# The mixing stage in another order, with one sequence spread over more rounds

**Profiler page.** The page is one execution under the profiler, slowest core; times in us unless marked ns, Lnnn a source line. Parts: engine busy times, 40 slices in busy tenths (PEclk is TensorE's granted clock), DMA queues, the critical chain, the costliest instruction groups (busy, mean ns, idle before and its releaser), DMA issues. The chain is left out here.

```text
span 3956.8 us, 78473 instructions
## 1 busy us (share of the span) xinstructions
PE 3373.0 (85%) x23650; PEld 2375.8 (60%) x23650; DVE 2915.4 (74%) x7965; ACT 1948.1 (49%) x4364; POOL 1603.0 (41%) x2142
## 2 busy tenths in 40 slices
PE   1799999999999788888875987899999688888886
PEld 0566666666666344444445986788888355555554
DVE  3788888888888566667656992778544688888885
ACT  1444544444454466666642433121222577777774
POOL 0345445444544555555530001323332245545443
PEclk9999999999999999999987998899999688777777
DMA  9211111111111255555558996766765534444431
GB/s 217 60 56 56 58 57 56 57 58 56 56 58 56 66 148 152 153 148 153 151 147 226 293 304 204 161 162 165 177 154 132 173 127 149 150 145 150 148 125 43
DMA packets 743680, 514.96 MB, mean 130 GB/s; under 512 B 364168, under 2 KB 695072, under 8 KB 740384
## 3 DMA queue, kind: packets, MB, share of 16 engines
q1 hardware_dynamic: 729104, 481.19, 44.7%
q0 software_dynamic: 9600, 29.37, 2.2%
q10 hardware_dynamic: 4752, 1.50, 0.2%
HBM read 307.29 MB, written 221.38 MB: 134 GB/s over the span
## 5 line engine op out<-in xcount | busy, mean ns | idle before, releaser
L634 PE MATMUL banks<-wgu,f_xT 128*128 128x352 f32 x2048 | 643.3, 467 | 27.3 <-ACT f_xT L578 23.6
L634 PEld LDWEIGHTS banks<-wgu,f_xT 128*128 128x128 f32 x2048 | 380.6, 191 | 252.3 <-issue 60.3
L938 PE MATMUL banks<-p_xT,wqkv 128*128 128x512 f32 x768 | 386.3, 633 | 40.5 <-DVE p_y L795 27.4
L652 PE MATMUL banks<-wd,f_hT 128*128 128x256 f32 (+1 forms) x1536 | 377.5, 387 | 2.6 <-ACT f_hT L602 2.6
L1161 PE MATMUL banks<-l_win,l_band 128*64 128x64 f32 x4096 | 301.4, 335 | 74.2 <-DMA l_band<-bands_d 53.8
L1161 PEld LDWEIGHTS banks<-l_win,l_band 128*64 128x64 f32 x4096 | 299.3, 169 | 76.2 <-issue 74.1
L652 PEld LDWEIGHTS banks<-wd,f_hT 128*128 128x128 f32 (+1 forms) x1536 | 280.7, 189 | 98.7 <-issue 42.4
L793 DVE SCALAR_TENSOR_TENSOR p_y<-banks,taps,p_y 128x511 f32<-128x511 f32 x320 | 237.0, 741 | 133.0 <-ACT p_y L862 127.4
L607 ACT COPY f_dn<-banks 128x256 f32<-128x256 f32 x128 | 47.9, 374 | 516.9 <-PE banks L652 516.9
L1696 DVE BATCH_NORM_STATS2 m_bn<-m_X 128x6 f32<-128x64 f32 x2048 | 268.2, 210 | 22.3 <-DMA m_X<-loc_d 16.6
L938 PEld LDWEIGHTS banks<-p_xT,wqkv 128*128 128x128 f32 x768 | 138.8, 199 | 203.3 <-issue 139.7
(11 more groups left out here) (234 smaller groups left out, 7827.5 us busy)
## 6 DMA issues: line engine op xcount, KB each, us to landing
loc_d<-l_loc SPq DMA_DIRECT2D x16, 2048.0 KB, 12.8
s_qk<-qkT_d SPq DMA_DIRECT2D x64, 512.0 KB, 6.4
m_X<-loc_d SPq DMA_DIRECT2D x64, 512.0 KB, 6.7
bands_d<-taps_d SPq DMA_DIRECT2D x4, 4096.0 KB, 37.6
f_x<-in_hidden_states SPq DMA_DIRECT2D x128, 128.0 KB, 2.1
xnT_d<-f_xT SPq DMA_DIRECT2D x128, 128.0 KB, 1.8
f_keep<-in_hidden_states SPq DMA_DIRECT2D x128, 128.0 KB, 2.0
acc_d<-f_dn POOLq DMA_DIRECT2D x128, 128.0 KB, 2.1
```

Source lines behind the costliest of these rows:

```text
L634: ins = t.matmul(psum[2 + 2 * m + half][:, 0:GH], xT[:, b, 2 + k, :], c["wgu"][:, k, at:at + GH], start=k == 0, stop=k == 1)
L652: ins = t.matmul(psum[1][:, 0:D], hT[0:w, b, k, :], c["wd"][0:w, k, :], start=k == 0, stop=k == 5)
L938: ins = t.matmul(banks[:, p % 2, :], c["wqkv"][:, k, i // 2, (i % 2) * P:(i % 2 + 1) * P], xT[:, b, k, :], start=k == 0, stop=k == 1)
```

**Starting point.**

| | before |
|---|---|
| median of three runs | 3969.05 us (3949.42 to 3972.76) |
| profiled execution, its own time | 3958.33 us |
| profiled execution, its span | 3956.8 us |
| VectorE busy, whole span | 2915.4 us (74%) |
| TensorE matmul busy, whole span | 3373.0 us (85%) |
| ScalarE busy, whole span | 1948.1 us (49%) |
| first load of `X` in the mixing stage | at 3075.8 us |
| last head statistics of `X` | at 3881.7 us |

**Reference program.**

```python
stats = jnp.concatenate([head_stats(t) for t in (local_short, local_long, delta_out, v_direct)], -1)
gate_in = jnp.concatenate([hidden_states, stats], -1)
logits = (jax.nn.gelu(gate_in @ Wg1 + bg1, approximate=False) @ Wg2 + bg2) / jax.nn.softplus(logit_temp)
p = jax.nn.softmax(logits, -1)
p = jnp.clip(p, PROB_FLOOR, None)
p = p / p.sum(-1, keepdims=True)
...
o = pw[..., 0:1] * local_short + pw[..., 1:2] * local_long + pw[..., 2:3] * delta_out + pw[..., 3:4] * v_direct
res_gate = jax.nn.sigmoid(hidden_states @ Wres + bres)
static = jax.nn.sigmoid(conv_res_logit)
o = o + (static[None, None, :] * res_gate)[..., None] * local_short
og_stats = jnp.concatenate([head_stats(o), head_stats(v_direct)], -1)
og_in = jnp.concatenate([hidden_states, og_stats], -1)
og = jax.nn.sigmoid(jax.nn.gelu(og_in @ Wog1 + bog1, approximate=False) @ Wog2 + bog2)
o = o * og[:, :, :, None]
o = rmsnorm(o, norm_w)
return o.reshape(B, L, -1) @ Wo
```

**Change tried.** The lists of all engines in `mix` get another order and other lags; a sequence is finished on VectorE in round t+5 where it was t+3, and stored in round t+6. The statistics of the third path go to the next round, and the order of the paths is changed. `combine_rest` is split: the rest of the mixing follows `combine` directly, and `stats_out` holds the statistics of the result. `pr` gets two buffers, and `fo`, `ss`, `cs` and `o` four. TensorE's functions `hidden_stats` and `hidden2` are each cut in two or three parts. The sync engine's program is unrolled in full, and loads `xT` one round later. The arithmetic is the same.

```diff
-    SHORT, LONG, DELTA, VAL = range(4)
+    SHORT, LONG, VAL, DELTA = range(4)
+    WEIGHT = (0, 1, 3, 2)
+    BNS, ABS = (SHORT, LONG, VAL, DELTA), (VAL, DELTA, LONG, SHORT)
...
-            pipeline(sp, B, [(0, load), (4, load_acc), (5, store)], 4)
+            unrolled(B, [(0, load), (1, load_x), (4, load_acc), (6, store)], 4)
...
-            pipeline(pool, B, [(1, value_features), (0, static_gate), (0, moments_in), (2, scale_heads), (1, moments_out)], 4)
+            pipeline(pool, B, [(1, value_features), (0, static_gate), (2, moments_out), (0, moments_in), (3, scale_heads)], 4)
...
             def logits(n, b):
                 dve.wait_ge(Z["logits_ready"], n + 1)
+                past(dve, Z["exp_done"], n, 1)
...
-            def combine_rest(n, b):
-                ch = chains["e"]
-                add_path(n, b, DELTA, ch.link)
-                add_path(n, b, VAL, lambda ins: mark(dve, ins, Z["mixed"], n))
+                for k in (LONG, DELTA):
+                    add_path(n, b, k, ch.link)
+                add_path(n, b, VAL, lambda ins: ins.then_inc(Z["mixed"], 1))
                 ch.end()
+
+            def stats_out(n, b):
+                dve.wait_ge(Z["mixed"], n + 1)
                 past(dve, Z["oss_ready"], n, 1)
...
-            pipeline(dve, B, [(0, stats(0)), (2, features2), (0, stats(1)), (1, logits), (0, stats(2)), (0, stats(3)),
-                              (1, weights), (2, gate), (1, combine), (0, features), (1, combine_rest), (3, finish)], 4)
+            pipeline(dve, B, [(1, stats(DELTA)), (2, logits), (3, features2), (4, gate), (2, weights), (2, combine),
+                              (2, stats_out), (1, features), (0, stats(SHORT)), (0, stats(LONG)), (5, finish),
+                              (0, stats(VAL))], 4)
...
-            pipeline(act, B, [(3, take_of), (2, take_fo), (0, absolute(0)), (2, gelu2), (1, exp_logits), (2, exp_gate),
-                              (0, absolute(1)), (0, norms), (0, take_fe), (0, gelu), (1, absolute2), (1, norms2)], 4)
+            pipeline(act, B, [(3, take_fo), (0, absolute(VAL)), (2, absolute2), (1, take_fe), (2, norms2), (1, gelu),
+                              (3, gelu2), (0, absolute(DELTA)), (3, exp_gate), (1, exp_logits), (4, take_of),
+                              (0, absolute(LONG)), (0, absolute(SHORT)), (0, norms)], 4)
...
-            pipeline(pe, B, [(2, hidden2), (2, gate), (3, output), (0, hidden), (0, hidden_stats), (0, logit), (2, turn_of)], 4)
+            pipeline(pe, B, [(4, turn_of), (1, logit), (3, gate), (0, hidden), (2, turn_fo), (2, hidden2), (4, output),
+                             (2, hidden2_stats), (0, turn_fe), (0, hidden_stats)], 4)
```

More of the change, by code:

```diff
@@ L257, in constants @@
         for i, k in enumerate(STATS):
-            loads.append((wg1s[4 * i:4 * i + 4, :], a["Wg1"][D:D + 16, :].rearrange("(t k) n -> k t n", k=4)[k]))
+            of_k = a["Wg1"][D:D + 16, :].rearrange("(t k) n -> k t n", k=4)[k]
+            loads += [(wg1s[4 * i:4 * i + 2, :], of_k[0:2]), (wg1s[4 * i + 2:4 * i + 3, :], of_k[3:4]), (wg1s[4 * i + 3:4 * i + 4, :], of_k[2:3])]
             for t in range(2):
@@ L1570, in mix @@
         w1, w2 = sb("w1", [P, 6, 4 * TPS * H]), sb("w2", [P, 6, TPS * H])
-        fe, fo = sb("fe", [P, 2, 4, 4, TPS]), sb("fo", [P, 2, 8, TPS])
-        ss = sb("ss", [P, 2, TPS * H])
+        fe, fo = sb("fe", [P, 2, 4, 4, TPS]), sb("fo", [P, 4, 8, TPS])
+        ss = sb("ss", [P, 4, TPS * H])
         feT, foT = sb("feT", [16, L]), sb("foT", [8, L])
         g1, g2 = sb("g1", [P, 2, L]), sb("g2", [P, L])
-        lg, pr, mx, sm = sb("lg", [P, TPS, 4]), sb("pr", [P, TPS, 4]), sb("mx", [P, TPS]), sb("sm", [P, 3, TPS])
-        c0, cs = sb("c0", [P, TPS, H]), sb("cs", [P, 2, TPS, H])
-        o = sb("o", [P, 2, TPS, D])
+        lg, pr, mx, sm = sb("lg", [P, TPS, 4]), sb("pr", [P, 2, TPS, 4]), sb("mx", [P, TPS]), sb("sm", [P, 3, TPS])
+        c0, cs = sb("c0", [P, TPS, H]), sb("cs", [P, 4, TPS, H])
+        o = sb("o", [P, 4, TPS, D])
         ez, og, f1, f2 = sb("ez", [P, TPS]), sb("og", [P, 2, TPS]), sb("f1", [P, TPS, H]), sb("f2", [P, TPS, H])
@@ L1597, in load, with load_x @@
                 past(sp, Z["abs_ready"], n, 4, 16)
+                past(sp, Z["bn_done"], n, 4)
                 past(sp, Z["mixed"], n, 4)
+                hold(sp, Z["fence_sp"])
+                for k in (SHORT, LONG, VAL, DELTA):
+                    src = {VAL: tok["v"][n], DELTA: tok["delta"][n], LONG: loc_d[n, 0], SHORT: loc_d[n, 1]}[k]
+                    sp.dma_start(X[:, b, k, :, :], src).then_inc(X_in[b], 16)
+                sp.dma_start(br[:, b, :, :], tok["br"][n]).then_inc(br_in[b], 16)
+            def load_x(n, b):
                 past(sp, Z["hid2_ready"], n, 4)
                 hold(sp, Z["fence_sp"])
-                for k in (VAL, DELTA, LONG, SHORT):
-                    src = {VAL: tok["v"][n], DELTA: tok["delta"][n], LONG: loc_d[n, 0], SHORT: loc_d[n, 1]}[k]
-                    sp.dma_start(X[:, b, k, :, :], src).then_inc(X_in[b], 16)
                 sp.dma_start(xT[:, b, :, :], xnT_d[n]).then_inc(xT_in[b], 16)
-                sp.dma_start(br[:, b, :, :], tok["br"][n]).then_inc(br_in[b], 16)
             def load_acc(n, b):
@@ L1662, in value_features @@
                 pool.wait_ge(Z["fe_ready"], n + 1)
-                past(pool, Z["fo_turned"], n, 2)
+                past(pool, Z["fo_turned"], n, 4)
                 pool.sem_inc(Z["fence_pool"], 1)
-                g.tensor_copy(fo[:, b % 2, 4:8, :], fe[:, b % 2, :, VAL, :]).then_inc(Z["vf_ready"], 1)
+                g.tensor_copy(fo[:, b, 4:8, :], fe[:, b % 2, :, VAL, :]).then_inc(Z["vf_ready"], 1)
             def static_gate(n, b):
                 here(pool, br_in, n, b)
-                past(pool, Z["c0_ready"], n, 2)
-                g.tensor_tensor(cs[:, b % 2, :, :], br[:, b, :, H:2 * H], bc(c["static"][:, :], TPS, 1), ALU.mult).then_inc(Z["cs_ready"], 1)
+                past(pool, Z["c0_ready"], n, 4)
+                g.tensor_tensor(cs[:, b, :, :], br[:, b, :, H:2 * H], bc(c["static"][:, :], TPS, 1), ALU.mult).then_inc(Z["cs_ready"], 1)
             def moments_in(n, b):
@@ L1679, in moments_out @@
                 past(pool, Z["fo_ready"], n, 1)
-                moments(chains["h"], bo, w2, ss[:, b % 2, :], n, Z["oss_ready"])
-            pipeline(pool, B, [(1, value_features), (0, static_gate), (0, moments_in), (2, scale_heads), (1, moments_out)], 4)
+                moments(chains["h"], bo, w2, ss[:, b, :], n, Z["oss_ready"])
+            pipeline(pool, B, [(1, value_features), (0, static_gate), (2, moments_out), (0, moments_in), (3, scale_heads)], 4)
         @block.vector
@@ L1690, in f @@
                 def f(n, b):
-                    if k == 0:
+                    if k == BNS[0]:
                         here(dve, X_in, n, b, 64)
@@ L1696, in f @@
                             ins = v.bn_stats(bn[:, (k * TPS + j) * H + h, :], path(b, k, j)[:, h, :])
-                    if k == VAL:
+                    if k == BNS[-1]:
                         ins.then_inc(Z["bn_done"], 1)
@@ L1724, in weights @@
                 ch.begin(dve, n)
-                ch.link(v.tensor_reduce(sm[:, 0, :], pr[:, :, :], AX.X, ALU.add))
-                ch.link(v.scalar_tensor_tensor(pr[:, :, :], bc(sm[:, 0, :], 4, 2), 0.02, pr[:, :, :], ALU.mult, ALU.max))
-                ch.link(v.tensor_reduce(sm[:, 1, :], pr[:, :, :], AX.X, ALU.add))
+                ch.link(v.tensor_reduce(sm[:, 0, :], pr[:, b % 2, :, :], AX.X, ALU.add))
+                ch.link(v.scalar_tensor_tensor(pr[:, b % 2, :, :], bc(sm[:, 0, :], 4, 2), 0.02, pr[:, b % 2, :, :], ALU.mult, ALU.max))
+                ch.link(v.tensor_reduce(sm[:, 1, :], pr[:, b % 2, :, :], AX.X, ALU.add))
                 ch.link(v.reciprocal(sm[:, 2, :], sm[:, 1, :]))
-                ch.link(v.tensor_tensor(pr[:, :, :], pr[:, :, :], bc(sm[:, 2, :], 4, 2), ALU.mult))
-                mark(dve, v.tensor_tensor(c0[:, :, :], cs[:, b % 2, :, :], bc(pr[:, :, 0], H, 2), ALU.add), Z["c0_ready"], n)
+                ch.link(v.tensor_tensor(pr[:, b % 2, :, :], pr[:, b % 2, :, :], bc(sm[:, 2, :], 4, 2), ALU.mult))
+                mark(dve, v.tensor_tensor(c0[:, :, :], cs[:, b, :, :], bc(pr[:, b % 2, :, 0], H, 2), ALU.add), Z["c0_ready"], n)
                 ch.end()
@@ L1734, in add_path @@
                 for j in range(TPS):
-                    oj = o[:, b % 2, j, :].rearrange("p (h e) -> p h e", h=H)
-                    ins = v.scalar_tensor_tensor(oj, path(b, k, j), pr[:, j, k:k + 1], oj, ALU.mult, ALU.add)
+                    oj = o[:, b, j, :].rearrange("p (h e) -> p h e", h=H)
+                    ins = v.scalar_tensor_tensor(oj, path(b, k, j), pr[:, b % 2, j, WEIGHT[k]:WEIGHT[k] + 1], oj, ALU.mult, ALU.add)
                 last(ins)
@@ L1740, in combine @@
                 dve.wait_ge(Z["c0_ready"], n + 1)
-                past(dve, Z["of_done"], n, 2)
+                past(dve, Z["of_done"], n, 4)
```

(40 more changed lines are left out.)

5 lines of the change are left out of this document (2 added, 3 removed).

**Forecast.** The prediction took a loop of waits through the engines, about 24.8 us a round instead of 26.0, to bound the mixing stage: 3969 - 37 (31 rounds x 1.2) + 3 for extra lag = 3935 us, range 3888 to 3978 us.

**Effect.** Change in run time: -0.46%.

The changed kernel takes 3948.86 us (median of 20 runs, 3935.0 to 3956.54), against 3965.73 us of the kernel before on the same chips: the ratio is 0.9954, with a 95% interval of 0.9940 to 0.9968. It is 17 us faster.

The account below looks back on a forecast made before the run.

Parts of the forecast that it names:

- the class that had been given 0.37: Whole kernel: a time within 1% of the kernel before, either way; chance 0.37.
- filling and emptying the longer pipeline: Ends of the mixing stage: extra lag costs little, as a few light rounds replace loaded ones; 3 us charged.
- The old round: Mixing stage before the change: 1966/64 = 30.7 sequences between 3100 and 3900 us, so 26.0 us a round.
- the prediction's own new round of 24.8 us: Mixing stage after the change: a loop estimated at about 24 to 25 us, over VectorE's 22.4; 1.2 us less a round.
- the 37 us that were put at the rounds: Mixing stage: saving of 31 rounds at 1.2 us each, 37 us.
- the ring behind it: Mixing stage: weights, mixing, statistics, GpSimd moments, norm, gelu, logits and output gate, exponentials, next weights; about 24 to 25 us.
- ScalarE's table loads: ScalarE in mixing: square roots and gelus become neighbours, three loads a round instead of five, 2 x 1.28 = 2.6 us less.
- VectorE would stop waiting for the exponential ahead of the weights: VectorE in mixing: features wait for norms made most of a round earlier; the old exponential wait was 2.3 us a round.
- The case for a slower time: TensorE's output and hidden matmuls before feature turning, clock 0.80: loop about 27 us, 4000 us; slower by over 1%: chance 0.18.

**Why the prediction came out as it did.**

The prediction said 3935 us, 34 us less than the 3969 us of the kernel before, by a round 1.2 us shorter; measured were 17 us less (0.9954, interval 0.9940 to 0.9968) by a round 0.7 us shorter. The direction was right, the size twice too large. Faster by over 1% had been given the greatest chance, 0.45; the measured 0.46% lies in the class that had been given 0.37.

**The main cause.** In this kernel each engine works its list in order, so a round is as long as the longest closed ring of waits through the lists. Before the change that ring ran through TensorE and ScalarE: gelu of the output gate, gate, output, hidden layer, turned features, gelu, logits, turning, magnitudes, a table load, 25.6 us a round. The new order opens that ring, and what stands in its place is a ring through VectorE and TensorE, 24.9 us a round: the last addition of one sequence frees the banks for the turning of the next, behind it stand logits and gate, then the exponentials, weights, mixing and statistics. The whole gain is that difference: 31 rounds went from 793.3 to 772.7 us, and filling and emptying the longer pipeline cost 0.2 us where 3 us had been charged. No engine's work set either round. Shown for the new ring: with only two neighbours exchanged on ScalarE's list and two on VectorE's, so that the output gate no longer stood between logits and weights, the mixing stage fell by another 30 us, with the same work; with the last addition moved ahead of 32 head statistics, three rounds of four became 0.8 us shorter.

The old ring is read from its chain, with some 60% of the time from 3300 to 3700 us on TensorE and most of the rest on ScalarE, and one run bears it out: in the old order, three useless matmuls a round in TensorE's waits brought the output's matmuls from 542 to 418 ns, the rounds became 0.6 us shorter, and VectorE's mixing then stood on 14.1% of the chain, where it had been on less than 2.4%. So a second ring through VectorE lay close behind the old one. Against a ring of TensorE and ScalarE alone stands that the hidden layer put into TensorE's wait ahead of the gate, in the old order, changed nothing (0.9994): TensorE then waited for the features instead.

**The old round was mis-sized; that is the step that failed.** The prediction took 26.0 us, from 1966/64 sequences between 3100 and 3900 us. That window ran 18 us beyond the last head statistics, at 3881.7 us, so it counted a stretch with none in it. From first features to last the 31 rounds took 793.3 us, 25.6 us each. With that, the prediction's own new round of 24.8 us would have given 0.8 us a round, 25 us in all. Of the 37 us that were put at the rounds, 20.6 came; 13 of the missing 17 us are this term.

**The new round was right, its ring was not.** The forecast of 24.8 us stands against 24.9 measured. But the ring behind it was to go through the moments on GpSimd and the norm to the gelu and the logits. In a round of the changed kernel's trace that path was ready 1.0 us too early: the gelu ended at 3431.26 us and the logits began at 3432.28, since the turning, waiting for VectorE's last addition, stood ahead of them. That the length agreed is luck: it was an estimate of 24 to 25 us and not a sum over a ring, and the ring that it described lies only 1 us a round below the one that closed.

**ScalarE's table loads.** The prediction counted 2.6 us a round less on ScalarE, three loads where there were five. That is what the work shows: ScalarE was busy 529.07 us of 700 before and 465.81 us after, though more rounds lie in the second stretch. But ScalarE is on the new ring with one exponential, 0.27 us a round, so the saving could not come out in the time as such. On the old ring one of the five loads did stand, 1.28 us ahead of the output gate's gelu; it went away together with that ring. The old order with that load alone taken out was not tried, so what part of the gain it could have brought by itself is open. The Trainium skill, page "ScalarE: Activation LUTs", section "What ACT_TABLE_LOAD costs", gives about 1283 ns for a load and about 1380 ns for a drain, some 2.66 us for a switch. The trace agrees with the load and shows no drain, so that a switch costs 1.28 us here, as these two neighbours of ScalarE in the kernel after, in order of time, show:

```profile
3403.91 1.28 ACT L1858 ACT_TABLE_LOAD   x1
...
3405.20 1.26 ACT L1858 ACTIVATE m_g<-banks,bg 128x512 f32<-128x512 f32 x2
```

The gelu begins 0.01 us behind its load. With the two gelus set apart again, five loads a round, the kernel took 4003.82 us, but by a wait of 4.2 us a round for TensorE that the new place brought; what the loads alone would cost was not settled.

**VectorE's waits.** That VectorE would stop waiting for the exponential ahead of the weights was right: 69.2 us of such waits became 0.6. But its idle share stayed (86.16 busy of 100 us before, 85.87 after). Between 3100 and 3900 us VectorE now waited 43.9 us for the logits, 27.6 for the output gate's exponential and 17.0 at the turn of the loop.

**TensorE's clock.** The case for a slower time was a ring of TensorE at a low granted clock, about 27 us a round; a round of 24.9 us shows that none of that length closed. The clock did fall, from 0.79 to 0.71 of full between 3150 and 3850 us, and the logits and the gate, now on the ring, ran at its lower level. It is not why the gain was small: with three useless matmuls a round in TensorE's waits the mixing stage of the kernel before became 21.1 us shorter and that of the changed kernel 21.0 us. Their granted clocks were then nearly equal, 0.82 and 0.80, and the change was worth 20 us of the stage either way.

**What to carry to other kernels.**

Where in-order engines are coupled by semaphores, follow the chain of waits round one period and write down its ring, before and after; a saving counts only as far as it lies on the ring, and a change that opens a ring gains only the distance to the next one. Count a period between equal events, first to last, and not in a window that runs into the end of the stage. Where short matmuls lie on the ring behind a wait of TensorE, try useless matmuls that fit into the wait. In the kernel before, three took 21.1 us off the stage, and seven, of which four took 3.27 us in a wait of 2.4 us, took nothing off the time (1.0011).

**What the runs showed of the hardware.**

Idle time of TensorE was paid twice in this kernel, as a wait and as a lower clock behind it. The granted clock (PEclk) in a round of the kernel after, in steps of 1 us:

```profile
core 0: us, PE busy (x) PEld busy (x) DVE busy (x) ACT busy (x) POOL busy (x), PEclk, DMA share, GB/s
...
3401.00:3402.00 1.00, 0.26 (x2) 0.21 (x2) 1.00 (x10) 0.57 (x1) 0.76 (x5) 0.96 0.00 0
3402.00:3403.00 1.00, 1.00 (x2) 0.48 (x2) 1.00 (x10) 0.00 (x0) 0.77 (x4) 0.50 0.00 0
...
3415.00:3416.00 1.00, 1.00 (x3) 0.44 (x2) 0.97 (x3) 1.00 (x6) 1.00 (x1) 0.71 1.10 351
```

The clock fell from 2.4 to 1.2 GHz just behind a stretch in which TensorE had waited for features and their copy (0.26 us busy of the 1 us ahead of the fall), and came back after some 14 us, behind logits, gate and part of the hidden layer; of the 25 us of a round the half at 1.2 GHz was the half with the ring's matmuls in it. Over 28 rounds the logits took 95.8 us, 3.4 us a round; with three useless matmuls a round in TensorE's waits they took 54.2 us, 1.9 us a round. The Trainium skill, page "TensorE: Matmul & The Clock Gate", section "HAM oscillation — how this bites in real kernels", describes a kernel whose array is throttled anew in each wait between groups of matmuls, so that every group starts cold. This trace agrees: the clock fell again in every round, and the logits took the 3.4 us that they take at 0.50 in each of the 28.

The turn of a rolled loop can stand on the ring. VectorE stood 3.38 us ahead of the body's first instruction in the kernel after, at most 0.9 us before, and at most 5.3 us with the last addition of a sequence moved ahead of 32 head statistics; in the kernel after it made every fourth round about 1.2 us longer. The Trainium skill, page "Runtime: NRT & Kernel Launch", section "Instruction fetch mechanics", says that a taken branch whose target is not held any more stalls the engine until its instructions are fetched; the place of the wait agrees, but a kernel without the loop was not tried, so the cause is argued and not shown.
